# A four-layer graph network on one core: interleaved layer norm statistics, a diagonal product moved to VectorE, two bias sums moved to GpSimd

### What is the reference?

```python
# layer 0: pairwise scores with their own norm, leaky relu, softmax over rows, sigmoid
e = (x @ a_i)[:, :, None] + (x @ a_j)[:, None, :]
e = (e - mean) * rsqrt(var + 1e-14) * adj + adj
alpha = softmax(where(e >= 0, e, 0.2 * e), axis=1)
x = _layernorm(x + sigmoid(einsum('bij,bjd->bid', alpha, x)))
# layer 1: graph attention, layer norm, relu (h_gat), then a GIN with an MLP
# h_gat = relu(_layernorm(attention output, gat_g, gat_b))
z  = ((1.0 + eps) * h_gat + A @ h_gat) @ W1 + b1
z  = relu(_layernorm(z, mlp_g, mlp_b))
x  = _layernorm(x + relu(z @ W2 + b2 + h_gat))
# layer 2: A is a row softmax, M the identity; diagonal and rest have their own weights
out = einsum('ij,bjg->big', A * M, h0) + einsum('ij,bjg->big', A * (1.0 - M), h1)
x  = _layernorm(x + out + bias)
# layer 3: graph attention and elu
x  = _layernorm(x + elu(attn @ (x @ W)))
```

### What does the change do?

- Layer norm statistics: one `bn_stats` reads two tiles interleaved, feature by feature, so that its separate moments of even and odd elements are those of the two tiles. No `bn_aggr` follows; variance times 128 is scaled where epsilon is added (on VectorE for B, on GpSimd for the others).
- Layer 2's diagonal part: TensorE transposes x, and VectorE multiplies the transposed x with the diagonal spread over all partitions, instead of a product with diagonal matrices on TensorE and a copy on ScalarE.
- The biases b2 and l2_bias are added to `hgat` and to `xD` by GpSimd, instead of by a matmul each into the product's bank. b1 and bp stay on TensorE.
- x is scaled from its second copy `xrA`, so that the load of the next `xA` waits for one reader fewer; the first steps of layer 0 for the next graph stand at the end of a turn.
- All engines' orders in fill, loop and drain, and the allotment of the eight PSUM banks, are new. The diff shows a small part of those.

```diff
         biases = sb("biases", [P, 4 * P + 2])
-        hi = sb("hi", [P, 4 * P + 2], BF16)
-        mid = sb("mid", [P, 4 * P + 2], BF16)
-        lo = sb("lo", [P, 4 * P + 2], BF16)
-        brows = sb("brows", [P, 4 * P + 2], BF16)
+        hi = sb("hi", [P, 2 * P + 2], BF16)
+        mid = sb("mid", [P, 2 * P + 2], BF16)
+        lo = sb("lo", [P, 2 * P + 2], BF16)
+        brows = sb("brows", [P, 2 * P + 2], BF16)
         bias_p = brows[:, 0:P + 2]
-        bias_1, bias_2, bias_l2 = (brows[:, P + 2 + k * P:P + 2 + (k + 1) * P].rearrange("p (a d) -> p a d", a=1)
...
-                                   .to_broadcast([P, NT, P]) for k in range(3))
+        def on_tiles(row):
+
+            return row.rearrange("p (a d) -> p a d", a=1).to_broadcast([P, NT, P])
+
+        bias_1 = on_tiles(brows[:, P + 2:2 * P + 2])
+        bias_2, bias_l2 = (on_tiles(biases[:, (k + 2) * P + 2:(k + 3) * P + 2]) for k in range(2))
 
...
+        for k in ln:
+            moments = ln[k]["st"][:].rearrange("p h (u c) -> p (h u) c", c=3)
+            ln[k]["mean"], ln[k]["m2"] = moments[:, :, 1], moments[:, :, 2]
+
+        def two_tiles(src, half):
+
+            return src[:, half * 2 * P:(half + 1) * 2 * P].rearrange("p (u d) -> p d u", u=2)
+
         IN_BANK = [
-            [("tE", 5), ("z", 3)],
-            [("pB2", 3), ("aggA", 2), ("pairA0", 1), ("h012B", 2), ("tB", 2)],
-            [("h3E", 5), ("xTB", 2), ("pE3", 5)],
-            [("sqA", 1), ("h3B", 2), ("aggE", 5)],
-            [("pB3", 3), ("sumA", 1), ("rowsA", 1), ("pE1", 5), ("pB0", 2)],
-            [("pB1", 3), ("h012E", 5), ("pairA1", 1), ("xTD", 4), ("outD", 4)],
-            [("x2", 4), ("xTE", 5), ("axD", 4), ("pE0", 5), ("pairA3", 1), ("pE2", 5), ("zT", 3)],
-            [("aggB", 3), ("gin", 3), ("pairA2", 1)],
+            [("pB2", 3), ("h012E", 5), ("tE", 5), ("z", 3), ("pB0", 2)],
+            [("pB3", 3), ("pairA1", 1), ("pE2", 5), ("zT", 3)],
+            [("x2", 4), ("pE0", 5), ("pE3", 5)],
+            [("xTE", 5), ("axD", 4), ("pE1", 5), ("tB", 2)],
+            [("pB1", 3), ("aggA", 2), ("pairA0", 1), ("pairA3", 1), ("xTD", 4)],
+            [("h3E", 5), ("rowsA", 1), ("pairA2", 1), ("h3B", 2)],
+            [("aggB", 3), ("gin", 3), ("xTB", 2), ("h012B", 2), ("outD", 4)],
+            [("sumA", 1), ("sqA", 1), ("aggE", 5)],
         ]
         BANK_OF = {use: k for k, uses in enumerate(IN_BANK) for use, _ in uses} | dict(
             adjT0=2, adjT1=4, adjT2=0, adjT3=3, count0=7, count1=0, count2=6, count3=2, offsets=5,
-            wT=3, offk=5, wa=5, selT0=4, edge0=6, selT1=0, edge1=2, val0=7, val1=6, val2=0, val3=2,
+            wT=3, offk=5, wa=5, selT0=4, edge0=6, selT1=0, edge1=2, val0=7, val1=6, val2=0, val3=2, diaT=1,
             attT0=2, attT1=0, attT2=3, attT3=2)
         ps = bank("ps", len(IN_BANK))
         def at(use, width=512):
...
             def load_xA(g):
                 sp.wait_ge(s["stA_ready"], g.last)
-                sp.wait_ge(s["xA_scaled"], g.last)
                 sp.dma_start(xA[:], x_v[g.g]).then_inc(s["xA_in"], 16)
...
             def fill(t):
-                t.once(load_adj)
+                t.once(load_adj, load_a)
                 t.graph(0, load_xA)
-                t.once(load_a, load_weights)
+                t.once(load_weights)
...
 
                 def step(g):
                     L = ln[k]
-                    if k == "B":
-                        pool.wait_ge(s["zzB"], g.now)
-                        pool.wait_ge(s["aggr_B"], g.now)
-                    else:
-                        pool.wait_ge(s["stats_" + k], g.now)
-                    eps = zzB[:] if k == "B" else consts[:, 2:3].to_broadcast([P, NT])
-                    pool.tensor_tensor(L["ve"][:], L["mv"][:, :, 1], eps, ALU.add).then_inc(s["ve_" + k], 1)
-                    pool.wait_ge(s["ve_" + k], g.now)
+                    pool.wait_ge(s["ve_B" if k == "B" else "bn_" + k], g.now)
                     pool.wait_ge(s["applied0_B" if k == "B" else "applied_" + k], g.last)
-                    pool.tensor_tensor(L["nm"][:], L["mv"][:, :, 0], consts[:, 3:4].to_broadcast([P, NT]),
+                    pool.tensor_tensor(L["nm"][:], L["mean"], consts[:, 3:4].to_broadcast([P, NT]),
                                        ALU.mult).then_inc(s["nm_" + k], 1)
+                    if k != "B":
+                        pool.tensor_scalar(L["ve"][:], L["m2"], 1.0 / P, LN_EPS, ALU.mult, ALU.add).then_inc(s["ve_" + k], 1)
+                        pool.wait_ge(s["ve_" + k], g.now)
                     pool.tensor_tensor(L["r"][:], L["ve"][:], consts[:, 0:1].to_broadcast([P, NT]),
                                        ALU.pow).then_inc(s["rstd_" + k], 1)
                     if k == "E":
...
+            def bias_C(g):
+                if g.first:
+                    pool.wait_ge(s["weights_in"], 16 * N_LOADS)
+                pool.wait_ge(s["applied_B"], g.now)
+                pool.wait_ge(s["qC_ready"], g.last)
+                pool.tensor_tensor(hgb[:], hgat[:], bias_2, ALU.add).then_inc(s["hgb_ready"], 1)
+
+            def bias_D(g):
+                if g.first:
+                    pool.wait_ge(s["weights_in"], 16 * N_LOADS)
+                pool.wait_ge(s["applied_C"], g.now)
+                pool.wait_ge(s["y_D"], g.last)
+                pool.tensor_tensor(xDb[:], xD[:], bias_l2, ALU.add).then_inc(s["xDb_ready"], 1)
+
...
             def turn(t):
-                t.run(rstd_D, 5)
-                t.run(rstd_C, 4)
-                t.run(rstd_B, 3)
-                t.run(centre_A, 1)
...
-                t.run(rest_A0, 1)
                 t.run(middle_A, 1)
                 t.run(rest_A1, 1)
                 t.run(low_A, 1)
                 t.run(rstd_A, 2)
                 t.run(rstd_E, 6)
+                t.run(bias_D, 4)
                 t.run(rstd_Z, 3)
                 t.run(norm_E, 6)
+                t.run(bias_C, 3)
+                t.run(rstd_D, 4)
+                t.run(rstd_C, 3)
+                t.run(rstd_B, 2)
+                t.run(centre_A, 0)
...
+                t.run(rest_A0, 0)
...
             def x2_C(g):
                 pe.wait_ge(s["zT_ready"], g.now)
                 bank_free(g, "x2")
-                features("x2", zT, w2_sb[:], bias_2).then_inc(s["x2C_in_psum"], 1)
-
-
-            def scale_xD(g):
-                if g.first:
-                    pe.wait_ge(*after("dia_ready", NT))
+                features("x2", zT, w2_sb[:]).then_inc(s["x2C_in_psum"], 1)
+
+
+            def spread_dia(once):
+                pe.wait_ge(*after("dia_ready", NT))
+                bank_free(once, "diaT")
+                mm(at("diaT"), ones[:], flat(dia[:]), start=True, stop=True).then_inc(*signal("diaT_in_psum"))
+
+            def transpose_xD(g):
                 pe.wait_ge(s["applied_C"], g.now)
                 bank_free(g, "xTD")
-                for i in range(NT):
-                    last = mm(at("xTD")[:, i * P:(i + 1) * P], xD[:, i], dia[:, i], start=True, stop=True)
-                last.then_inc(s["xD_scaled"], 1)
+                transpose("xTD", xD).then_inc(s["xD_transposed"], 1)
 
             def ax_D(half):
                 def step(g):
...
             def out_D(g):
                 if g.first:
                     pe.wait_ge(s["weights_in"], 16 * N_LOADS)
-                    pe.wait_ge(*after("brows_ready", 3))
                 pe.wait_ge(s["axT_ready"], g.now)
                 pe.wait_ge(s["xTdD_ready"], g.now)
                 bank_free(g, "outD")
-                mm(tiles(at("outD")), onesb[:], bias_l2, start=True, stop=False, skip_group_check=True)
                 for i in range(NT):
                     dst = at("outD")[:, i * P:(i + 1) * P]
-                    mm(dst, axT[:, i * P:(i + 1) * P], l2w1[:], start=False, stop=False, skip_group_check=True)
+                    mm(dst, axT[:, i * P:(i + 1) * P], l2w1[:], start=True, stop=False, skip_group_check=True)
                     last = mm(dst, xTdD[:, i * P:(i + 1) * P], l2w0[:], start=False, stop=True, skip_group_check=True)
                 last.then_inc(s["outD_ready"], 1)
 
...
 
             normal_rows0, normal_rows1, normal_rows2, normal_rows3 = (normal_rows(i) for i in range(NT))
 
-            def stats_of(k, src=None):
+            def stats_of(k, src, ready):
+
                 def step(g):
-                    L = ln[k]
-                    y = src or (lambda i: L["y"][:, i])
-                    dve.wait_ge(s["y_" + k] if src is None else s["z_in_psum"], g.now)
-                    dve.wait_ge(s["nm_" + k], g.last)
-                    for i in range(NT):
-                        last = v.bn_stats(L["st"][:, i], y(i))
+                    dve.wait_ge(s[ready], g.now)
+                    dve.wait_ge(s["ve_" + k], g.last)
+                    for half in range(NT // 2):
+                        last = v.bn_stats(ln[k]["st"][:, half], two_tiles(src, half))
                     last.then_inc(s["bn_" + k], 1)
-
-                def join(g):
```

(148 more changed lines are left out.)

1212 lines of the change are left out of this document (588 added, 624 removed).

### What does the profiler show before the change?

One profiled execution on the slowest core, in us unless ns is written; L12 is line 12 of the kernel. 1 busy time (PEld: TensorE's weight loads), 2 busy tenths in 40 slices (PEclk: granted clock), 3 DMA queues, 4 the chain that ended last, 5 costly groups with the idle time before them and its releaser, 6 DMA issues.

```text
span 1188.6 us, 28920 instructions
## 1 busy us (share of the span) xinstructions
PE 1103.5 (93%) x7752; PEld 907.9 (76%) x7752; DVE 1055.8 (89%) x3894; ACT 964.7 (81%) x2453; POOL 594.6 (50%) x1250
## 2 busy tenths in 40 slices
PE   4779999999999999999999999999999999999964
PEld 3457777888777888887778888877778888788743
DVE  6887999999999999999999999999999899997642
ACT  3566888888888888888888889888888898888753
POOL 4243435555564555556555555555545554553422
PEclk7799999999999999999999999999999999999976
DMA  3010001110011111000111110101111010010000
GB/s 76 19 36 19 27 28 46 31 31 22 22 35 35 35 35 35 26 28 17 35 35 35 35 35 26 35 9 35 35 35 35 29 37 30 17 46 10 28 9 19
DMA packets 59478, 36.17 MB, mean 30 GB/s; under 512 B 3872, under 2 KB 54816, under 8 KB 59424
## 3 DMA queue, kind: packets, MB, share of 16 engines
q1 hardware_dynamic: 59424, 35.54, 10.0%
HBM read 18.75 MB, written 8.39 MB: 23 GB/s over the span
## 4 chain that ended last, share of the span: by engine, by line
PE 58%; POOL 10%; issue 9%; DVE 5%; ACT 2%; DMA 1%; POOLq 0%; SPq 0%; ACTq 0%; DVEq 0%
PE ps L965 14%; PE ps L893 7%; PE ps L949 6%; PE ps L982 4%; PE ps L1025 4%; PE ps L934 4%; PE ps L744 4%; PE ps L737 3%; POOL rirA L559 2%; PE ps L1014 2%; PE ps L880 2%; PE ps L1043 2%; PE ps L1042 2%; PE ps L919 1%; DMA xA<-in_x_dram 1%
## 5 line engine op out<-in xcount | busy, mean ns | idle before, releaser
L965 PE MATMUL ps<-hE,pTE 128*128 128x128 f32 x1024 | 131.0, 277 | 0.2
L982 PE MATMUL ps<-gin_j,hgat 128*128 128x512 f32 x256 | 124.4, 610 | 3.0 <-DVE gin_j L1495 1.8
L965 PE MATMUL ps<-hB,pTB 128*128 128x128 f32 x1024 | 125.3, 275 | 0.7 <-DVE pTB L1626 0.6
L893 PE MATMUL ps<-xsA,pA 128*128 128x128 f32 x1024 | 124.4, 275 | 0.0
L965 PEld LDWEIGHTS ps<-hE,pTE 128*128 128x128 f32 x1024 | 122.8, 193 | 0.9 <-issue 0.6
L1025 PE MATMUL ps<-att_j,xD 128*128 128x512 f32 x256 | 122.3, 601 | 0.8 <-ACT xD L2207 0.8
L965 PEld LDWEIGHTS ps<-hB,pTB 128*128 128x128 f32 x1024 | 119.4, 192 | 1.4 <-DVE pTB L1626 1.1
L893 PEld LDWEIGHTS ps<-xsA,pA 128*128 128x128 f32 x1024 | 119.4, 192 | 0.4 <-issue 0.3
L2250 ACT ACTIVATE pA<-vA,nmA,rirA 128x512 f32<-128x512 f32 x128 | 107.0, 845 | 6.3 <-DVE vA L1683 5.3
L2312 ACT ACTIVATE pE<-wE,mnE 128x512 f32<-128x512 f32 x128 | 92.4, 723 | 20.9 <-DVE mnE L1613 20.8
L1595 DVE SCALAR_TENSOR_TENSOR wE<-ps,hE,y2E 128x512 f32<-128x512 f32 x128 | 92.1, 739 | 13.8 <-ACT y2E L2282 13.7
(11 more groups left out here) (238 smaller groups left out, 3084.6 us busy)
## 6 DMA issues: line engine op xcount, KB each, us to landing
xA<-in_x_dram SPq DMA_DIRECT2D x32, 256.0 KB, 2.9
xrA<-in_x_dram SPq DMA_DIRECT2D x32, 256.0 KB, 2.7
xrB<-xB SPq DMA_DIRECT2D x32, 256.0 KB, 2.3
out_dram<-xout SPq DMA_DIRECT2D x32, 256.0 KB, 2.3
adj_i<-in_adj_dram SPq DMA_DIRECT2D x1, 1024.0 KB, 5.5
a<-in_L_gnn_a_dram SPq DMA_DIRECT2D x2, 64.0 KB, 5.1
w_sb<-in_L_gnn_W_dram SPq DMA_DIRECT2D x2, 64.0 KB, 3.7
l2w<-in_L_gnn_W_dram SPq DMA_DIRECT2D x2, 64.0 KB, 3.2
```

The lines of the kernel that those rows point to most:

```text
L893: last = mm(at("aggA")[:, i * P:(i + 1) * P], pA[:, j, i * P:(i + 1) * P], xsA[:, j], start=(j == 0), stop=(j == NT - 1))
L965: last = mm(at("agg" + n)[:, i * P:(i + 1) * P], att[n]["pT"][:, i, j], att[n]["h"][:, j, 0:P], start=(j == 0), stop=(j == NT - 1))
L982: last = mm(at("gin"), hgat[:, j], gin_j[:, j], start=(j == 0), stop=(j == NT - 1))
```

### How fast was the old version?

| | before |
|---|---|
| time, median of 3 runs | 1194.18 us (1192.84 to 1195.81) |
| span of the profiled execution, first to last instruction | 1188.6 us |
| TensorE matmul busy | 1103.5 us, 93% |
| TensorE weight load busy | 907.9 us, 76% |
| VectorE busy | 1055.8 us, 89% |
| ScalarE busy | 964.7 us, 81% |
| GpSimd busy | 594.6 us, 50% |
| busy in the 250 us from 500 to 750: TensorE, VectorE, ScalarE, GpSimd | 245.0, 237.6, 217.8, 139.7 us |
| one turn of the loop, start to same start (499.76 to 533.42 us) | 33.66 us |
| one VectorE product of 128x512 out of PSUM (L1626) | 0.669 us |
| ScalarE copy of the diagonal product, 128x512 (L2341) | 0.598 us |
| VectorE idle before the dot products of layer 0 (L1641), by what ended it | x loads 13.2 us, a loads 7.6 us |
| mean granted TensorE clock, share of full speed | 0.972 (1.00 from 150 to 1100 us) |

### What was predicted before the run?

TensorE was taken to bound the loop; 1194 us less 29 (0.90 us per graph over 32 graphs) and less 4 outside the loop gave 1161 us, between 1149 and 1175.

### Did it help?

The kernel now needs 1.2% less time.

| | before | changed |
|---|---|---|
| time, median of 4 runs each | 1193.64 us (1192.84 to 1195.81) | 1178.03 us (1176.25 to 1179.11) |
| ratio to before, 95% interval | | 0.9876 (0.9859 to 0.9893) |
| span of the profiled execution | 1188.6 us | 1176.8 us |

The change gained 15.6 us, 1.2%, and 33 were forecast. The profiled execution of before was some 3 us faster than its median (the spans of the other profiled executions here lie 1.7 to 1.9 us under their times), so the two traces show 11.8 us of the 15.6. Four biases, not three, were added on TensorE before (bp, b1, b2 and l2_bias); two of them moved.

A forecast was written before the change was run, and what follows sets the result against it.

The forecast's parts named there:

- 33 were forecast: Whole kernel: 29 us saved on TensorE over 32 graphs and about 4 us outside the loop.
- That TensorE sets the pace: Loop: TensorE, 98% busy from 500 to 750 us, bounds it, so start-to-start distances of its groups count.
- The prices on TensorE: Loop: two bias matmuls at 0.22 us removed save 0.44 us, transposes for the diagonal product save 0.46 us.
- 0.90 us times 32 graphs: TensorE's saving of 0.90 us per graph, counted for all 32 graphs, makes 29 us.
- the guessed 4 us: Outside the loop: 3 to 5 us from VectorE's 7.6 us wait for the a vectors, now loaded ahead of x.
- VectorE gets some 10% of room and doesn't take over: Loop: VectorE loses 2.3 us of joins and more, gains a 0.67 us product, ends near 90% busy.
- The rival: Loop: GpSimd's 2.2 us sums delay short operations TensorE needs, 72 us in all, about 1233 us; chance of slower 0.05.

### Why was the prediction wrong?

The main cause of the measured gain is the loop: a turn fell from 33.84 to 33.02 us, 18 us over its 22 turns (some 2 of them from one odd turn in the trace before), and 0.60 of these 0.82 us come from the new orders together with the interleaved statistics, not from TensorE's shorter work. With the diagonal product and both bias sums put back on TensorE, orders and statistics as changed, the turn was 33.24 us and the kernel still took 0.9933 (0.9914 to 0.9952) of the time before. Neither half does it alone: the interleaved statistics alone, in the kernel before, left the turn at 33.85 us; the new orders with the old statistics (TensorE's work as before, the joins right behind them) took 35.74 us per turn. Which of the new orders does it was not tested; the trace shows TensorE's waits shorter at several steps, most at the transposes of layer 3's softmax (2.06 to 1.81 us) and behind the squares of layer 0 (0.38 to 0.14 us).

1. **That TensorE sets the pace: right as a share, wrong as a step to the price.** It was busy for 98% of the stretch from 500 to 750 us before and after. The prediction concluded that what is taken from TensorE shows in full. But its order is fixed, and behind several groups the next step hung on another engine. With all new operations in the old orders the turn was 33.65 us: of 0.90 us taken away 0.19 showed. The span from the transposes of layer 1's x to the first product with them was 1.54 us before and 1.48 with the shorter xD work between; ScalarE's copy set it. This is the step that failed first.

2. **The prices on TensorE: right.** 0.22 us for a bias matmul, 0.46 us saved by transposes for the diagonal product, start to start in both traces.

3. **0.90 us times 32 graphs: wrong.** Only 22 turns run at the loop's pace. For the loop the sum would have been 22 x 0.90 = 19.8 us, and 18.0 were measured. That these are close is luck: most of it came by the other cause. For the ten graphs outside, 9 us were counted and another 4 guessed from the load of the a vectors. That load no longer held VectorE up (7.6 us before), but its dot products of graph 0 started at 8.62 us instead of 7.56, behind a mask: the guessed 4 us didn't come. Measured in all: up to graph 3 3.7 us lost, behind graph 25 2.5 us lost. So 13 us of gain were forecast where 6.2 us were lost. That is 19 of the 21 us by which the traces miss the sum.

4. **The fill's order: not looked at.** The diff showed that in the fill VectorE's first work is the masks and that TensorE squares graph 0's sums behind the once-only counts. I priced only the earlier load. The transposes for the first row sums of graph 0 moved from 18.54 to 22.98 us, and graph 0's product in layer 2 from 100.2 to 108.1. With only the early fill back in the old order the kernel took 0.9827 (0.9810 to 0.9843) and graphs 0, 3 and 25 all came over 6 us sooner, so the new early fill costs 6 us that no later step gives back. How much of it is TensorE's lower clock (0.92 against 0.98 of full speed from 60 to 150 us) is open.

5. **VectorE gets some 10% of room and doesn't take over: right in size, wrong in weight.** It lost 3.0 us of statistics per graph and gained a product of 0.68. The prediction treated this as off the path of the time. With TensorE's work moved and the old statistics the kernel took 1.0229 of the time before, with VectorE busy for 240 of 250 us: without the statistics the change is a loss.

6. **GpSimd: the risk was named, in the wrong form and size.** Two sums were put at 4.5 us per graph and took 2.6. The rival was that they hold up the short operations in GpSimd's queue. With the sums back on TensorE the turn fell from 33.02 to 32.84 us and the kernel to 0.9840 (0.9823 to 0.9856): moving them was worth less than nothing, 0.44 us of TensorE work against waits of 0.62. That delayed short operations cost time doesn't show. With the diagonal product on TensorE, where no sum ran beside a masked minimum of layer 1 (the row extreme for the softmax), moving the bias sums left the turn as it was (33.24 and 33.25 us): the 0.44 us came back as a longer wait for layer 1's softmax, 1.75 instead of 1.33 us at twelve transposes. In the changed kernel one minimum per turn ran beside a sum and took 0.88 us instead of 0.68, and the transposes behind it 1.86 instead of 1.38; the kernel lost 0.18 us per turn by the move.

So the forecast gain came out 17 us too large (33 against 16): the gain in the loop was near what TensorE's shorter work would have given there, but for another reason, and the rest was counted where TensorE doesn't set the pace.

### What carries over to other kernels?

In a software pipeline with fixed orders an engine that is 98% busy hides waits in the gaps between starts; before pricing work taken from it, look at what the next step in its order waits for, and take start-to-start distances across the slot. Multiply a saving of the loop by the turns of the loop only, and follow the first graph through the fill by itself, since here its delay of 6 us reached the end unchanged. When a change consists of moves and new orders, put the moves back one by one in the new orders: here one of them (the bias sums) was a loss.

### What did the runs show of the hardware?

A GpSimd sum of 128x512 with both inputs in SBUF took 1.12 us as `hgb` and 1.49 as `xDb` in the mean, and VectorE took 0.67 for a product of that size out of PSUM. The Trainium skill, GPSIMD Engine Reference, section Engine selection, has GpSimd about twice as slow on elementwise operations with two inputs; this trace has 1.7 to 2.2 times.

The sums slow VectorE where it reads two tensors in SBUF: of the 128 masked minima of layer 1 (row extremes for the softmax, over scores and mask in SBUF) in the changed kernel the 23 that ran for a time together with the `hgb` sum took 0.89 us in the mean, the 105 clear of it 0.68. The instruction between them (leaky relu of the scores), which has one of its inputs in PSUM, took 0.74 us with and without. The Trainium skill, GPSIMD Engine Reference, section Specifications, states this: GpSimd shares its SBUF interfaces with VectorE, and instructions with two SBUF inputs contend. By that rule the trace agrees in which instruction suffers.

One statistics instruction over two interleaved tiles (256 elements, neighbours 512 bytes apart) cost 0.38 us of busy time, two over one tile each 0.44. So reading two tiles interleaved was no dearer than reading them one by one.
